# GpSimd's scatters of the attention's destination terms: from one image's block attention to the dilated attention of three images

### Which function is being tuned?

```python
h = (x_flat @ W_gat).reshape(M, HEADS, NUM_EXPERTS)
a_src = (h * att_src).sum(-1)
a_dst = (h * att_dst).sum(-1)
e = jax.nn.leaky_relu(a_src[src] + a_dst[dst], negative_slope=0.2)
e_max = jax.ops.segment_max(e, dst, num_segments=M)
ee = jnp.exp(e - e_max[dst])
denom = jax.ops.segment_sum(ee, dst, num_segments=M)
alpha = ee / (denom[dst] + 1e-16)
agg = jax.ops.segment_sum(h[src] * alpha[:, :, None], dst, num_segments=M)
```

### What was edited?

The terms of image b (0 to 2) are loaded by a transfer of their own once they are stored. The 32 scatters of image b wait for that load and for `s_p2` of image b+1: four for each of the 8 units of its dilated attention, one after every second tap. Image 3's own terms are loaded and scattered as before. DVE's wait in the node stage counts three loads in place of one.

```diff
 def edges_pool(pool,n,d,tick,V):
+    pool.wait_ge(n.np_rdy,1)
     for t in range(NT):
-        if t==0: pool.wait_ge(n.np_rdy,1); pool.wait_ge(n.ad_ld,16)
-        if t==NT-NT//IMGS: pool.wait_ge(n.ad_ld2,16)
-        if t%2==0 and 8<=t<NT-NT//IMGS: pool.wait_ge(n.s_ao,64*(IMGS-1)+t//2-3)
+        b,i=t//TILES,t%TILES
+        if b<IMGS-1:
+            if i==0: pool.wait_ge(n.ad_ld,16*(b+1))
+            pool.wait_ge(n.s_p2,72*(b+1)+9*(i//4)+2*(i%4)+1)
+        elif i==0: pool.wait_ge(n.ad_ld2,16)
         pool.indirect_dma_start(out=d["AEXP"],out_offset=IOA(ap=n.SIX[:,t:t+1],axis=0),in_=n.ADN[:,t,:],in_offset=None,bounds_check=4096*128-1,oob_is_err=False).then_inc(n.ad_sc,16)
...
+def dst_loads(sp,n,d,b):
+    sp.wait_ge(n.t_st,32*(b+1))
+    if b: sp.wait_ge(n.ad_ld,16*b)
+    sp.dma_start(n.ADN[:,b*TILES:(b+1)*TILES],d["ADT"].rearrange("(t p) c -> p t c",p=P)[:,b*TILES:(b+1)*TILES]).then_inc(n.ad_ld,16)
 def edges_sync(sp,n,d,SA,tick,V):
...
-    sp.wait_ge(n.t_st,32*(IMGS-1))
-    sp.dma_start(n.ADN[:,0:first],adt[:,0:first]).then_inc(n.ad_ld,16)
...
-    dve.wait_ge(n.tbn_ld,16*4); dve.wait_ge(n.ad_ld,16); dve.wait_ge(n.ad_ld2,16)
+    dve.wait_ge(n.tbn_ld,16*4); dve.wait_ge(n.ad_ld,16*(IMGS-1)); dve.wait_ge(n.ad_ld2,16)
...
-            for b in range(1,IMGS): image_loads(sp,n,d,b)
+            for b in range(1,IMGS):
+                image_loads(sp,n,d,b)
+                if b>1: dst_loads(sp,n,d,b-2)
+            dst_loads(sp,n,d,IMGS-2)
```

### What does the profiler show before the change?

The page is one execution under the profiler, slowest core; times in us unless marked ns, Lnnn a source line. Parts: engine busy times, 40 slices in busy tenths (PEclk is TensorE's granted clock), DMA queues, the critical chain, the costliest instruction groups (busy, mean ns, idle before and its releaser), DMA issues.

```text
span 7321.3 us, 84797 instructions
## 1 busy us (share of the span) xinstructions
PE 3180.6 (43%) x32140; PEld 1979.4 (27%) x32141; DVE 3408.2 (47%) x6941; ACT 1543.3 (21%) x3954; POOL 2635.4 (36%) x2472
## 2 busy tenths in 40 slices
PE   0011157687997798778873122222222222222204
PEld 0011146543773485256622000000000000000104
DVE  9999965567767685845674111111111111111128
ACT  0000034321751373045410011111111111111100
POOL 0000013210000000023003777777777777777450
PEclk9965578786997798678875555655655655655657
DMA  2000040001000100010003222222222222222207
GB/s 79 0 0 0 0 167 13 22 11 29 12 2 1 38 4 1 0 28 3 2 0 42 27 32 32 32 32 32 32 32 32 32 32 32 32 32 32 63 7 247
DMA packets 259708, 227.82 MB, mean 31 GB/s; under 512 B 115005, under 2 KB 222954, under 8 KB 250282
## 3 DMA queue, kind: packets, MB, share of 16 engines
q0 software_dynamic: 78944, 29.28, 6.4%
q1 hardware_dynamic: 99786, 99.91, 4.4%
q10 hardware_dynamic: 80640, 93.86, 4.2%
HBM read 100.42 MB, written 121.39 MB: 30 GB/s over the span
## 4 chain that ended last, share of the span: by engine, by line
PE 27%; another core or an unknown queue 23%; DVE 18%; issue 16%; DVEq 7%; ACT 4%; DMA 3%; POOL 2%; ACTq 1%; SPq 0%; POOLq 0%
DVE SA_ L1308 3%; PE PSB L1160 3%; PE PSB L382 3%; DVE SA_ L1298 2%; PE PSB L527 2%; PE PSB L366 2%; PE PSB L679 2%; POOL VPAD L961 2%; DVE SA_ L583 2%; PE PSB L352 1%; DVEq L1389 1%; PE PSB L392 1%; PE PSB L661 1%; DMA VPAD<-s_TNT 1%
## 5 line engine op out<-in xcount | busy, mean ns | idle before, releaser
L951 POOL DMA_INDIRECT SA_<-s_T,GIX x2048 | 2192.7, 1071 | 657.8 <-issue 657.8
L1160 PE MATMUL PSB<-VPAD,EH 128*128 128x512 f32 x512 | 303.0, 756 | 1996.2 <-DMA VPAD<-s_TNT 1819.6
L943 POOL DMA_INDIRECT s_AEXP<-fill,SIX x128 | 141.3, 1104 | 2331.9 <-DMA fill<-s_ADT 2122.7
L899 DVE TENSOR_TENSOR XPAD<-SA_ 128x256 f32<-128x256 f32 x32 | 14.2, 443 | 1833.9 <-DMA SA_<-s_T,GIX 1779.5
L1160 PEld LDWEIGHTS PSB<-VPAD,EH 128*128 128x128 f32 x512 | 122.1, 247 | 2199.0 <-DMA VPAD<-s_TNT 1863.3
L850 POOL DMA_INDIRECT SA_<-s_SK,BLKI x128 | 146.0, 1140 | 1251.8 <-DVE BLKI L1441 978.7
L1164 PE MATMUL PSB<-SA_,EW 128*128 128x512 f32 x512 | 346.7, 826 | 345.4 <-ACT SA_ L1145 233.1
L303 ACT ACTIVATE PRX<-PSB,MX 128x144 f32<-128x144 f32 x1024 | 375.3, 379 | 417.0 <-DVE MX L224 414.2
L1412 PE MATMUL PSB<-ident,SA_ 128*128 128x128 f32 x448 | 83.3, 369 | 837.2 <-DVE SA_ L1379 575.3
L1149 ACT ACTIVATE VPAD<-PSB,PRX 128x512 f32<-128x512 f32 x128 | 87.9, 687 | 1308.3 <-remote 918.5
L1145 ACT ACTIVATE SA_<-PSB,PRX 128x512 f32<-128x512 f32 x256 | 175.9, 687 | 777.3 <-remote 431.5
(11 more groups left out here) (365 smaller groups left out, 7485.6 us busy)
## 6 DMA issues: line engine op xcount, KB each, us to landing
SA_<-s_T,GIX POOLq DMA_INDIRECT x2048
s_Y<-VPAD ACTq DMA_DIRECT2D x32, 1024.0 KB
s_R<-zero SPq DMA_DIRECT2D x96, 256.0 KB
s_R<-XPAD ACTq DMA_DIRECT2D x32, 768.0 KB
SB_<-s_Y SPq DMA_DIRECT2D x16, 1024.0 KB, 5.4
SA_<-s_Y SPq DMA_DIRECT2D x16, 1024.0 KB, 7.2
s_AEXP<-zero SPq DMA_DIRECT2D x32, 256.0 KB, 3.0
SA_<-in_x SPq DMA_DIRECT2D x16, 512.0 KB
```

What stands on the lines that cost most here:

```text
L951: pool.indirect_dma_start(out=n.G[:,s,c,:],out_offset=None,in_=d["T"],in_offset=IOA(ap=n.GIX[s][:,c:c+1],axis=0)).then_inc(n.gath[s],16)
L1160: pe.matmul(PSB[:,(m%4)*512:(m%4+1)*512],n.WM1[:,m//2,(m%2)*P:(m%2+1)*P],n.TNC[:,s,:],start=True,stop=True).then_inc(n.moe_h,1)
```

### How long did it take before?

| | before |
|---|---|
| time, median of 3 | 7333.31 us (7291.48 to 7333.96) |
| profiled execution, its own time | 7323.2 us |
| its span | 7321.3 us |
| busy PE / DVE / ACT / POOL | 43% / 47% / 21% / 36% |
| L943, the scatters: busy, mean of one | 141.3 us, 1104 ns (128 of them) |
| L943, idle ahead of them, ended by L237 | 172.1 us |

### What did the forecast say?

Images run one after the other, and each stage's slowest engine sets the end, TensorE in the block attention. 7333 us, minus 107 saved there, plus 10 for scatters beside the dilated attention, gives 7236 us, range 7200 to 7280.

### Faster or slower?

The kernel now needs 1.5% less time.

The changed kernel takes 7205.58 us (median of 4 runs, 7188.64 to 7220.64) against 7333.64 us before (7291.48 to 7334.39). The ratio is 0.9846, with a 95% interval of 0.9819 to 0.9872: faster by about 1.5%. The profiled execution of after spans 7202.6 us, that of before 7321.3 us, so the two traces differ by 118.7 us.

What follows compares the result with a forecast made beforehand.

Steps and rivals of the forecast that it cites:

- The saving: Image 3's block attention: taking all 96 scatters out saves 106 to 108 us, all on the path.
- price of 1.1 us for a scatter: Image 3's block attention: about 108 us more than its neighbours, spread over 96 scatters.
- The cost beside the dilated attention: Dilated attention, images 1 to 3: 32 more scatters each, 0 to 0.3 us per scatter, 0 to 30 in all, likeliest 10.
- 2.5 matmuls per us: Dilated attention: TensorE has 479 matmuls in 192 us, against 25 per us in block attention, so few instructions to fetch.
- The mechanism: Image 3's block attention: TensorE runs out of instructions while scatters' descriptors move; L366 idles 28.2 us on "issue".
- The supply of instructions: Image 3's block attention: TensorE lacks instructions while descriptors move, said to explain L366's 28.2 us idle.
- The clock: Image 3's block attention: granted clock falls after the gaps, 0.80 against 0.99 in image 2; no separate time given.

Runs made afterwards that it cites:

- the phase experiment: Changed kernel with the 96 scatters put back beside the block attention, one per second window, released at the end of TensorE's L366 burst instead of on L237: 7217.13 us.

### Why was the prediction right, and where its reading missed?

**The main cause.** The kernel gained because image 3's block attention no longer runs beside scatters: it takes 236.3 us where it took 345.5 us, 109.2 of the 118.7 us between the two traces. A scatter costs there only when GpSimd works on it, ahead of its first packet, while TensorE runs a burst of 48 short matmuls (L366), once per window. With the 96 scatters put back beside the block attentions, one for every second window, each of the three took 260 us and the kernel 7285.27 us; with the very same scatters released at the burst's end instead of at L237 (the instruction that closes a window), they took 237 us and the kernel 7217.13 us. The old release, L237, comes close to the next burst: with the scatters put back, the burst starts 0.1 to 1.1 us behind the start of L237 and GpSimd 1.08 us (median) behind it, which put two thirds of the scatters onto the bursts.

**The saving: right.** Forecast were minus 106 to 108 us, from image 3's block attention against its neighbours; measured were minus 109.2 us in the trace. Its price of 1.1 us for a scatter (108/96) is low: 8 of the 96 went out ahead of that stage and the other 88 beside 44 of its windows, two for every window, so it was 1.2 us. The forecast of 7236 us held, with the measured 7205.58 us near the lower end of 7200 to 7280.

**The cost beside the dilated attention: mis-sized.** The prediction added 10 us (0 to 30) for 96 scatters there. They cost nothing that shows: with them left out altogether the kernel took 7212.72 us, against 7205.58 us with them, and the taps of the dilated attention take 177.8 to 182.4 us from first to last with them and 177.6 to 188.9 us without. In image 1, DVE waits for TensorE at these taps (L580) 24.0 us beside the scatters and 24.5 us in the kernel before, without them. A cost of a few us would be lost in that spread. Why the stage is immune was argued from its 2.5 matmuls per us; that it has no burst like L366 fits the phase experiment, but no run put such a burst there.

**The mechanism: half right.** The prediction read the idle time as TensorE running out of instructions while the descriptors move. The place was right, the moment was not, and the kind is not shown. With one scatter per two windows the stall runs from 0.6 to 1.3 us after the scatter's start, and over the whole of one such stall no DMA packet was under way. With all rows out of range, and 0.05 MB moved in place of 0.18 MB, image 3's block attention still took 319.0 us. With memsets on GpSimd in place of the scatters, beside the same bursts, the three block attentions took 235.6 to 237.4 us. So it is what GpSimd does for an indirect DMA ahead of its packets. That this is the making of the descriptors is the likeliest reading, not shown: the stall ends 0.3 us after the scatter's 0.97 us of busy time. The supply of instructions is not shown as the cause either: in the kernel before, the packets of TensorE's instruction queue took 1.12 us on average beside the scatters and 1.07 us in image 2's block attention; and where the burst was already out when the scatter began, its signal to DVE came late, 1.33 us after the scatter's start. What TensorE and GpSimd share in that time stays open.

The first packet of a scatter came 1.55 us (median) after its start on GpSimd. The Trainium skill, "DMA: Bandwidth & Descriptors", section "Latency and other measured facts", gives about 1 us to the first byte of a software DMA, for the emission. The trace agrees in kind; the time here is the longer one, and it is the one to go by.

**The clock: a part of the old loss.** In the kernel before, the granted clock averaged 0.83 in image 3's block attention and 0.99 in image 2's. With one scatter for every second window, on L237, it stayed at 0.98 and a scatter cost 0.74 us; with the same scatters behind the bursts it stayed at 0.99. So the stalls cost twice in the kernel before: once themselves, and once by the lower clock that came with them. No run separated the two, but rows of the kernel before do in part. Two stretches of image 3's block attention at the upper level (2.4 GHz, 1.00), then two at the lower (1.2 GHz, 0.50); each row has the span and its length, then busy us and instructions of PE, PEld, DVE, ACT and POOL, then the granted clock:

```profile
3315.50:3349.60 34.10, 25.70 (x599) 19.38 (x600) 19.56 (x44) 16.62 (x62) 13.46 (x13) 1.00 0.02 3
3380.40:3414.50 34.10, 28.10 (x703) 22.82 (x707) 21.97 (x50) 20.37 (x73) 14.57 (x15) 1.00 0.03 4
3240.40:3254.10 13.70, 13.28 (x154) 10.98 (x162) 6.06 (x13) 5.91 (x21) 2.00 (x3) 0.50 0.02 3
3301.90:3315.50 13.60, 12.97 (x174) 10.85 (x167) 5.71 (x13) 7.02 (x23) 2.91 (x3) 0.50 0.01 2
```

With 5,931 matmuls to 64 windows, a window took 4.9 us at the upper level and 7.7 us at the lower one, against 3.7 us in image 2. A mean of 0.83 puts about 118 of the 345.8 us at the lower level, some 15 windows of 7.7 us; at 2.9 us more for each, the clock is worth about 44 us of the 108. If TensorE were the limit throughout, it would be (0.99 - 0.83) x 345.8 = 55 us. Both are estimates.

**What was not foreseen.** The medians differ by 128 us, the traces by 118.7 us and the forecast by 97 us. Of the difference between the traces and the forecast, 13.2 us lie ahead of image 0's first tap, nearly all of it in its block attention (383.2 and 370.0 us). The change puts no scatter there, and that stretch took 378.7 to 390.0 us in five other traces; this part is most likely spread between executions, and luck for the size of the gain. With the 109.2 us, and 4.5 us that image 3's taps took longer, it makes up 117.9 of the 118.7 us.

The stage that is left shows the same pattern. In image 0's block attention the sort's gathers, also indirect DMAs of GpSimd, wait on L237 two for every window, and in the trace of after the short matmuls (L366) stand idle on "issue" there (no semaphore, no data) for 24.3 us, and the clock is at 0.84:

```profile
L366 PE MATMUL PSB<-INDB,SA_ 32*64 32x144 bf16 x2928 | 67.0, 249 | 26.1 <-issue 24.3
...
1030.40:1400.70 370.30, 297.85 (x5931) 229.74 (x5930) 195.58 (x434) 177.82 (x637) 138.98 (x120) 0.84 0.13 42
```

It takes 370.0 us against 236 to 237 us in the other images. How much of these 133 us the gathers' phase would give back was not tried; the DMA queues are also busier there (0.13 against 0.01).

### What carries over to other kernels?

An engine with free time is not a free place for its work: look at what the others run in that very microsecond. Where indirect DMAs from GpSimd run beside bursts of short matmuls as here, either move them to a stage without such bursts, or keep the stage and release them by the semaphore that the burst's end raises: with one scatter for every second window that gave back as much (7217.13 us), by one line on top of the loads of each image. With two for every window, as in the kernel before, it was not tried. A semaphore chosen to pace work also sets its phase, and the same stretch in the neighbouring image is a quick way to see what a phase costs.

### What did the runs show of the hardware that was not expected?

- One indirect DMA of 128 rows of 16 bytes, busy 0.97 us on GpSimd, holds up a burst of 48 short matmuls on TensorE from 0.6 to 1.3 us after its start, before its first packet; in some places also for 0.2 to 0.6 us earlier on. Started 1.5 us behind the burst's first matmul, it does not, and two memsets of 0.52 us in its place do not.
- The same work of GpSimd can delay TensorE's signal to DVE: L224, which waits for the burst's end, began 2.04 us after the burst's first matmul, where it begins after 0.89 us (median) with no scatter.
- With all rows out of range the DMA still cost GpSimd 1.00 us and sent its 32 packets, and it held TensorE up: L366 stood idle 23.4 us, and image 3's block attention took 319.0 us where 236.3 us is its time without scatters.
